# The maxima of a head: a row through memory in place of a transpose on TensorE

### Which function is being tuned?

```python
q = q / scale
scores = jnp.einsum('bqhd,bkhd->bhqk', q, k)
scores = jnp.where(causal_mask[None, None], scores, NEG)
attn = jax.nn.softmax(scores, axis=-1)
out = jnp.einsum('bhqk,bkhd->bqhd', attn, v).reshape(b, s, HIDDEN)
...
x = _layernorm(x + _L0_attn_ref(x, L0_attn_w_qkv, L0_attn_w_out), axis=-1)
x = _layernorm(x + _L0_ffn_ref(x, ...), axis=-1)
```

### What was edited?

The columns of maxima are stored by DMA to a memory tensor `max_rows` as a row of a head (word by word), and a second DMA loads this row into the Q stack. The `turn` items on TensorE and VectorE are gone. The first 24 items, now all row products, stand among the V products; 7 items per 4 tiles follow, where it was 9. A head's store is issued by SyncE at the tile of its last row product, its load at the next tile. In the diff, parts that only rename or declare are cut.

```diff
 
 
 ROWS = (
-    (((0, 0, 0, 256), (256, 2, 512, 256)), ((0, 0, 256, True), (6, 256, 256, True))),
-    (((0, 1, 0, 512),), ((1, 0, 512, True),)),
+    (((0, 0, 0, 256), (256, 2, 512, 256)), ((0, 0, 256, True), (5, 256, 256, True))),
+    (((0, 1, 0, 512),), ((2, 0, 512, True),)),
     (((0, 2, 0, 512),), ((4, 0, 512, False),)),
-    (((0, 3, 0, 512),), ((5, 0, 512, False),)),
+    (((0, 3, 0, 512),), ((6, 0, 512, False),)),
     (((0, 3, 512, 512),), ((7, 0, 512, True),)),
 )
 NR = len(ROWS)
...
     for h in range(H):
         for r in range(NR):
             items.append(("row", h, r))
-            if r == 0 and h > 0:
-                items.append(("turn", h - 1, 0))
             if (h, r) in ((12, 1), (15, 3)):
                 items.append(("inverse", (h - 12) // 3, 0))
-    return items + [("turn", H - 1, 0), ("inverse", 2, 0), ("inverse", 3, 0)]
+    return items + [("inverse", 2, 0), ("inverse", 3, 0)]
 
 
 ITEMS = row_items()
 AT = {item: n for n, item in enumerate(ITEMS)}
-BEFORE = AT[("turn", PAIRS - 1, 0)] + 1
 ROWS_PER_JOB = 4
+BEFORE = 6 * ROWS_PER_JOB
 LOOPED = AT[("inverse", 2, 0)]
 
 
 def items_end(g):
-    return min(LOOPED, BEFORE + 9 * (g + 1) // 4)
+    return min(LOOPED, BEFORE + 7 * (g + 1) // 4)
 
 
 def items_of(g):
...
                                      words(stage_k[m][first:first + DH, (0, 1, 0)[row], :, :, :]
                                            ).rearrange("r b o g -> r (b o g)")).then_inc(qk_ld[pair], 16)
 
+                def store_max(h):
+
+                    sp.wait_ge(neg_done, h + 1)
+                    sp.dma_start(io["max_rows"][h].rearrange("(t p) -> p t", t=TT), words(neg_cols[h % 4][:, :]),
+                                 allow_slow_non_contiguous=True).then_inc(max_st[h % 4], 16)
+
                 def load_max(h):
 
-                    sp.wait_ge(rows_read, AT[("turn", h, 0)] + 1)
+                    sp.wait_ge(max_st[h % 4], 16 * (h // 4 + 1))
+                    if h >= 4:
+                        sp.wait_ge(s_full, PER_PAIR * (h // 2 - 2) + 1)
                     sp.dma_start(words(qs[h // 4 % 2][3 * DH:3 * DH + 1, h % 4, :]),
-                                 words(neg_row[h % 4][:, :])).then_inc(max_ld[h % 4], 16)
+                                 io["max_rows"][h:h + 1, :]).then_inc(max_ld[h % 4], 16)
 
                 def store_o(pair):
 
...
                     sp.dma_start(k_dram[:, m * P:(m + 1) * P, :].rearrange("c p n -> p c n"),
                                  words(stage_k[m]).rearrange("p c b o g -> p c (b o g)")).then_inc(k_staged[m], 16)
                 for h in range(PAIRS):
-                    load_max(h)
+                    store_max(h)
+                    if h > 0:
+                        load_max(h - 1)
                     if h == 2:
                         for i in range(2):
                             sp.dma_start(wd_raw[i], io["wd"][i]).then_inc(wd_ld[i], 16)
+                load_max(PAIRS - 1)
                 staged_wait(sp, q_staged[2:] + k_staged[2:])
                 sp.wait_ge(bf_done, BUTTERFLY)
                 sp.dma_start(wd_raw[3], io["wd"][3]).then_inc(wd_ld[3], 16)
...
 
                 for g in range(NT + LAG + 2):
                     for h in range(H):
-                        if h >= PAIRS and tile_of(("turn", h, 0)) == g:
+                        if h >= PAIRS and tile_of(("row", h, NR - 1)) == g:
+                            store_max(h)
+                        if h >= PAIRS and tile_of(("row", h, NR - 1)) + 1 == g:
                             load_max(h)
                     for pair in range(H // 2):
                         if last_tile(2 * pair + 1) + LAG + 1 == g:
...
             def _(dve):
                 nc.vector.memset(warm[:, :], 0.0).then_inc(warm_done, 1)
                 nc.vector.memset(eps[:, :], EPS).then_inc(scales_done, 1)
+                for s in range(2):
+                    nc.vector.memset(neg[s][:, 0:2, 1], -MASKED).then_inc(neg_set, 1)
 
                 def job_low(n):
                     dve.wait_ge(pj_hi, n + 1)
...
                         nc.vector.tensor_tensor(o_half[h % 2], o_half[h % 2], b, ALU.mult).then_inc(rows_read, 1)
                         return
                     dve.wait_ge(rows_full, n + 1)
-                    if kind == "turn":
-                        if h >= 4:
-                            dve.wait_ge(max_ld[h % 4], 16 * (h // 4))
-                        nc.vector.tensor_copy(neg_row[h % 4][:, :], b[0:TT, 0:P]).then_inc(rows_read, 1)
-                        return
                     if r in MASKED_ROWS and h >= 1:
                         dve.wait_ge(rows_read, AT[("row", h - 1, r)] + 1)
                     for result, col, w, masked in ROWS[r][1]:
-                        out = neg[h % 2][:, result:result + 1]
+                        out = neg[h % 2][:, result // 2, result % 2:result % 2 + 1]
                         if masked:
 
                             mm = nc.vector.tensor_tensor_reduce(
...
                     mm.then_inc(rows_read, 1)
                     if r == NR - 1:
                         dve.wait_ge(rows_read, n + 1)
-                        nc.vector.tensor_reduce(neg[h % 2][:, 2:4],
-                                                neg[h % 2][:, 4:8].rearrange("p (half t) -> p t half", half=2),
-                                                AX.X, ALU.min).then_inc(neg_done, 1)
+                        if h >= 4:
+                            dve.wait_ge(max_st[h % 4], 16 * (h // 4))
+                        nc.vector.tensor_reduce(neg_cols[h % 4][:, :], neg[h % 2][:, :, :], AX.X, ALU.min
+                                                ).then_inc(neg_done, 1)
 
                 done = 0
+                dve.wait_ge(neg_set, 2)
                 for n in range(4, NJ - NB):
                     job_low(n)
                 while done < BEFORE:
...
                     out = bank(ROW_BANKS[n % 2])
                     if n >= 2:
                         pe.wait_ge(rows_read, n - 1)
-                    if kind == "turn":
-                        pe.wait_ge(neg_done, h + 1)
-                        mm = nc.tensor.transpose(out[0:TT, 0:P], neg[h % 2][:, 0:TT], eye_f[:, :])
-                    elif kind == "inverse":
+                    if kind == "inverse":
                         pe.wait_ge(inverse_ld[h % 2], 16 * (h // 2 + 1))
                         mm = nc.tensor.matmul(out, select[:, :], sums[h % 2], start=True, stop=True)
                     else:
...
     "ws_ug": [P, 2 * FT], "ws_dp": [D], "masks": [P, P + G + 2 * P], "eye": [P, P], "select": [KT, P],
 }
 
-_SCRATCH = {"q_parts": [2, D, QN], "k_parts": [2, D, S]}
+_SCRATCH = {"q_parts": [2, D, QN], "k_parts": [2, D, S], "max_rows": [H, QN]}
 
 
 def kernel(**inputs):
```

More of the change, by code:

```diff
@@ L176, in build @@
         select = sb("select", [KT, P], F32)
-        neg = [sb(f"neg_max{s}", [P, 8], F32) for s in range(2)]
+        neg = [sb(f"neg_max{s}", [P, TT, 2], F32) for s in range(2)]
+        neg_cols = [sb(f"neg_cols{s}", [P, TT], F32R) for s in range(4)]
         su_ug = sb("su_ug", [P, KT], F32)
@@ L227, in build @@
         row_mask = at("row_mask", XR + 22528, [BANK])
-        neg_row = [at(f"neg_row{s}", XR + 16384 + s * P, [P], F32R, TT) for s in range(4)]
         masked_rows = {r: at(f"masked_rows{r}", XR + 23040 + n * BANK, [BANK]) for n, r in enumerate(MASKED_ROWS)}
@@ L270, in build @@
         qk_ld = [sem(f"qk_ld{s}") for s in range(PAIRS)]
+        max_st = [sem(f"max_st{s}") for s in range(4)]
         max_ld = [sem(f"max_ld{s}") for s in range(4)]
         rows_full, rows_read = sem("rows_full"), sem("rows_read")
-        neg_done = sem("neg_done")
+        neg_set, neg_done = sem("neg_set"), sem("neg_done")
         s_full, exp_done = sem("scores_full"), sem("exp_done")
```

### What did one profiled run look like?

How to read it: one execution, slowest core, us unless ns; L and a number is a source line. 1 busy time by engine, 2 the same in 40 slices (tenths; PEclk the granted TensorE clock), 3 DMA queues, 4 the chain that set the end, 5 groups by cost and what they waited for, 6 DMA issues and landing times.

```text
span 332.2 us, 4357 instructions; the slowest of 8 cores (328.5 to 332.2 us)
## 1 busy us (share of the span) xinstructions
PE 319.5 (96%) x1609; PEld 234.4 (71%) x1609; DVE 145.5 (44%) x340; ACT 140.1 (42%) x209; POOL 175.2 (53%) x88
## 2 busy tenths in 40 slices
PE   8799999999999999999997999999999999999993
PEld 3588888866555555555665788888888888888882
DVE  0553515778666657662347423332411042322255
ACT  2224621115445535558747564655532333222210
POOL 4516299939999999980220357877725350000000
PEclk9799999999999999999999999999999999999999
DMA  5968997849725660041440012131132400000002
GB/s 47 253 201 276 355 227 203 293 195 329 183 52 128 146 154 21 11 135 25 145 136 2 0 64 65 66 123 65 63 110 79 127 1 0 2 0 0 1 34 95
DMA packets 14541, 36.64 MB, mean 110 GB/s; under 512 B 3812, under 2 KB 4152, under 8 KB 13496
## 3 DMA queue, kind: packets, MB, share of 16 engines
q1 hardware_dynamic: 14520, 36.36, 37.2%
HBM read 26.80 MB, written 5.24 MB: 96 GB/s over the span
## 4 chain that ended last, share of the span: by engine, by line
PE 87%; DVE 5%; DMA 4%; ACT 1%; issue 1%; SPq 1%; DVEq 0%
PE psum L1096 26%; PE psum L1105 11%; PE psum L1000 10%; PE psum L928 8%; PE psum L895 7%; PE psum L957 7%; PE psum L982 6%; PE psum L954 3%; DMA raw<-in_wqkv 3%; PE psum L1063 2%; PE psum L1082 2%; PE psum L919 1%; PE psum L986 1%; DVE masked_rows L763 1%; PE psum L1021 1%
## 5 line engine op out<-in xcount | busy, mean ns | idle before, releaser
L1096 PE MATMUL psum<-xt,wug_part 128*128 128x512 f32 x384 | 88.7, 389 | 0.1
L1096 PEld LDWEIGHTS psum<-xt,wug_part 128*128 128x128 f32 x384 | 72.0, 188 | 15.6 <-issue 0.5
L531 POOL TENSOR_TENSOR wug_part<-wug_raw,wug_part 128x1024 fp32r<-128x1024 f32 x16 | 38.4, 2401 | 50.7 <-ACT wug_part L603 50.7
L610 ACT ACTIVATE probs<-psum 128x1024 f32<-128x1024 f32 (+1 forms) x40 | 37.4, 939 | 38.3 <-PE psum L986 38.1
L763 DVE CUSTOM_DVE_ANT_0 masked_rows<-psum,row_mask 128x256 f32<-128x256 f32 (+1 forms) x64 | 34.4, 557 | 22.6 <-PE psum L928 21.9
L1105 PE MATMUL psum<-wd_hi,h_part 128*128 128x512 f32 x128 | 39.6, 389 | 0.0
L1000 PE MATMUL psum<-probs,v_all 128*33 128x512 f32 (+7 forms) x256 | 38.4, 413 | 0.0
L858 DVE SCALAR_TENSOR_TENSOR hidden<-psum,ws_ug,silu 128x512 f32<-128x512 f32 x16 | 12.0, 751 | 58.4 <-PE psum L1096 58.4
L928 PE MATMUL psum<-k_stacks,q_stacks 96*128 96x512 f32 (+1 forms) x96 | 36.4, 414 | 1.0 <-DVE neg_max L763 1.0
L515 POOL TENSOR_TENSOR spare<-wd_raw 128x1024 f32<-128x1024 f32 x12 | 28.2, 2372 | 0.5
L515 POOL TENSOR_TENSOR wd_raw<-spare 128x1024 f32<-128x1024 f32 x12 | 28.2, 2371 | 0.4
(11 more groups left out here) (103 smaller groups left out, 418.0 us busy)
## 6 DMA issues: line engine op xcount, KB each, us to landing
wug_raw<-in_wug SPq DMA_DIRECT2D x16, 512.0 KB, 3.3
wd_raw<-in_wd SPq DMA_DIRECT2D x4, 1024.0 KB, 7.9
q_stacks<-q_parts SPq DMA_DIRECT2D x24, 128.0 KB, 3.2
k_stacks<-stage_k SPq DMA_DIRECT2D x24, 128.0 KB, 3.2
k_stacks<-k_parts SPq DMA_DIRECT2D x12, 256.0 KB, 4.8
raw<-in_wqkv SPq DMA_DIRECT2D x8, 256.0 KB, 8.6
q_parts<-stage_q SPq DMA_DIRECT2D x4, 512.0 KB, 8.3
k_parts<-stage_k SPq DMA_DIRECT2D x2, 1024.0 KB, 5.9
```

The source lines that it names most:

```text
L531: nc.gpsimd.tensor_tensor(wug[f % 3][1], wug_raw[f % 2], words(wug[f % 3][0]), ALU.subtract).then_inc(wug_done, 1)
L610: nc.scalar.activation(probs[g % NP][:, 0:n], bank(2 * (g % 2), n), ACT.Exp, scale=SCALE).then_inc(exp_done, 1)
L1096: mm = nc.tensor.matmul(bank(banks[f % 2]), wug[f % 3][wp][:, which, k, :], xt[xp][:, k, :], start=x == 0, stop=x == 11)
```

### What were the times without the change?

| | |
|---|---|
| time, median of 3 runs (range) | 353.86 us (352.87 to 356.32) |
| the profiled execution's own time | 333.95 us |
| span of the slowest core in it | 332.2 us |
| TensorE matmul busy | 319.5 us (96%) |
| VectorE busy | 145.5 us (44%) |
| ScalarE busy | 140.1 us (42%) |
| GpSimd busy | 175.2 us (53%) |
| chain that ended last, TensorE's share | 87% |

### What did the forecast say?

The prediction took TensorE to bound the kernel where the change acts. A wait of +4.8 us less 3.2 us saved gave +1.6 us, with a few tenths more for the first pair's maxima: 355.7 us, range 351.5 to 360.

### What happened to the run time?

The changed kernel takes 509.0 us (501.7 to 520.1, 10 runs); the kernel before took 353.3 us (333.3 to 378.4, 10 runs) beside it.

The account below looks back on a forecast made before the run.

Parts of the forecast that it names:

- 3.2 us off for the transposes: Chain from 50 to 160 us: 16 transposes hold 2.4 us; with waits for the minimum, 3.2 us leave the path.
- one wait of 4.8 us: Tile 35: head 15's load, behind pair 5's output stores, arrives at about 155.4 us; TensorE stands some 4.8 us.
- a landing like the 1.7 us of another small transfer: Head 15's load: issued at 153.65 us, it lands like another small transfer, in 1.7 us.
- Most loads have several tiles to spare: Attention tiles: heads' last rows fall in tiles 0 to 33, most loads have several tiles to spare, not head 15's.
- The sum of the terms without the store: Whole kernel: +4.8 us wait less 3.2 us saved gives +1.6 us; a few tenths more for the first pair's maxima.
- the right side: Whole kernel: 355.7 us, somewhat slower; chances: slower by over 1% 0.35, within 1% 0.48, faster by over 1% 0.17.

Follow-up runs that it names:

- the run with six forms in a quiet late stage: Kernel before, plus six forms of a 2 KB transfer, twice each, in the late stage with empty DMA queues, SyncE waiting for each: 341.4 us.

### Why was the prediction wrong?

It said 355.7 us, +0.5%; the kernel took 509.0 us, +52%.

**The step that failed: the price of the store.** The prediction took 3.2 us off for the transposes and added one wait of 4.8 us, for the last head's row. It gave the trip through memory "a landing like the 1.7 us of another small transfer", taken from a 2 KB copy between places on the chip, and applied it to the load alone; the store in front was given no time of its own. By size the two are alike, by pieces and target they aren't: that copy moves longer runs on the chip, this store writes 512 single words side by side into one row of memory. In the changed kernel it landed after 16.7 us in the median (9.9 to 31.0). In a late stage where a core's queue was empty it took some 10 us, and up to 19.5 us when the neighbouring core had the same store out. There the same bytes in runs of 16 bytes took 1.4 to 3.2 us, words written 512 bytes apart 1.9 to 3.1 us, where the neighbour had no such store out when they were issued, and words written on the chip under 4 us, with the issue of four transfers. **The main cause of the 52% is therefore the store of single words into a row of memory:** with the store left out, the row loaded from constants on the chip, and all else as in the change, the kernel took 336.4 us, 1.0% over the time before; with the same bytes stored in 16-byte runs and SyncE's order untouched 365.0 us (+9.2%); with the words written straight to their place on the chip 352.1 us (+5.7%).

**How 16 landings became 173 us.** They stood one behind the other. "Most loads have several tiles to spare" counted tiles of about 2 us against a trip taken to be short; a landing of 17 us is eight tiles. SyncE, in program order, waits for a store to land before it issues the load, and behind that load stand the next head's store, the Q and K stacks of later pairs and the outputs: 15 such waits, 210 us. With the loads moved as late as they may stand the kernel took 445 us, so this much of the order made some 60 of the 175 us, and not all of it was gone: SyncE still stood 36 us for stores. A landing also reaches what nobody made wait for it. Word stores added to the kernel before, which nothing waited for, still made it 11% slower together with as many transfers of other forms: three transfers issued behind word stores took 14 to 17 us. And in the quiet stage all 11 transfers of other forms that took over 4 us (7.0 to 12.7) had begun while the neighbouring core had a store into a row out; in the changed kernel all eight cores store such rows in the same stretch. The waits put TensorE to half its clock: 112.9 us busy in the attention stage where it was 82.9, at a mean granted clock of 0.60 where it was 1.00. The Trainium skill, "TensorE: Matmul & The Clock Gate", Part 1, has this as the rule: the throttled state is the default, and activity releases it; the trace agrees (0.50 while TensorE stood from 134 to 148 us).

**What held.** The wait at tile 35 was forecast at 4.8 us; with the store left out it was 3.9 us, by the mechanism named: the load of head 15 behind pair 5's four output stores. The sum of the terms without the store was forecast at +1.6 us; the run without the store gives +3.5 us (1.1 to 5.8). The 3.2 us for the transposes taken off TensorE were not measured by themselves. An estimate: beside the 3.9 us that run had a wait of 2.1 us for a K stack, and 5.3 us at half the clock lose about 2.6 us, 8.6 us in all; since only 3.5 us came out, some 5 us were gained. The drop of the clock behind a stop was no term of the prediction. The sum came out near the forecast by terms that were each off. The forecast of the whole was on the right side, with 1.8 us where the spans differ by 172.8; that is luck, as the wait of 4.8 us that put it there isn't what made the kernel slower.

**What the profile could have told.** The page of before had no store of single words, so its rows had no price for one, and a row of another form was taken in its place. The Trainium skill, "DMA: Bandwidth & Descriptors", Rules for kernel authors, says that a strided last dimension becomes one descriptor per element and should be made contiguous; the page of the profile agrees: packets rose from 14541 to 22894, 8353 more, and 16 heads of 512 words are 8192. The Trainium skill, "DMA: Bandwidth & Descriptors", Why small descriptors are slow (HBM only), says that copies on the chip don't pay the penalty of small descriptors; the run with six forms in a quiet late stage agrees for words on the chip, 3.8 to 3.9 us in 15 of 16 landings, against 7.6 us and more for words into a row of memory. In memory it was not smallness alone: words 512 bytes apart landed in 1.9 to 3.1 us on six cores.

**Left open.** Why words side by side take about 20 ns each, when 512 words that lie 512 bytes apart take 1.9 to 3.1 us in all and a 16-byte run no more than 1.6 us / 128 = 12 ns with all fixed time in it; and by what means a store into a row holds back other transfers, the neighbouring core's and perhaps its own core's. How the 175 us divide between a store's own 10 us and what the neighbour adds isn't known, as no run had only one core of a pair store. Words spread over memory in the changed kernel, and a second queue for the stores, weren't tried.

### What carries over to other kernels?

Price a small DMA by its pieces, by how close they lie and by its target, not by its bytes: take the landing of a transfer of the same form from a trace, or measure one in a quiet stage before building on it, and read it on every core: on the slowest core words 512 bytes apart looked as slow as words in a row (10 us), on six others they took 2 to 3 us. A column that must become a row is cheap on TensorE here (16 transposes of 0.27 us, off and on the path) and dear as single words into a row of memory. And before a queue that works in order gets a wait for a landing, list what stands behind it: each of those inherits the landing.

### What was unexpected of the hardware?

Packets done is not landed: DMA engines were busy for a fraction of a microsecond with a store that landed 18.9 us after its issue. Words side by side in a row of memory took 7.6 to 19.5 us, words 512 bytes apart 1.9 to 3.1 us on the six cores whose neighbour had no such store out when they were issued. Words read from memory were three times as fast as words written side by side (3.3 us against 10). A store into a row reached another core: while the neighbour's was out, a whole row landed after 10.1 us in place of 1.2, words read after 12.1 and 12.4 us in place of 3.3. And a word store that nobody waits for isn't free: a K stack issued 3.8 us behind one took 17.0 us on the chain.
